# Differential attention on one core: the product with v one slot later behind a projection, a ring of five mixedT buffers, one y1 buffer, large products in other odd slots

## The chip, the cores and the metric

The kernel runs on one core of a Trainium2 chip. The metric is the device time of one execution in microseconds (us); the time before is the median of three runs. Engines: PE is TensorE (matmuls and transposes), DVE VectorE, ACT ScalarE, POOL GpSimd, SP the queue that issues most DMAs.

## What is computed

A post-norm decoder layer on `x` of 8 batch elements × 256 rows × 512: differential attention, then a long convolution, then a gated feed-forward with ternary weights, each followed by a residual sum and a layer norm. Only attention is touched by the change. In the reference it is, for 16 heads of dimension 32:

```python
q1, k1, q2, k2, v = (_heads(x @ w.T) for w in (q1_w, k1_w, q2_w, k2_w, v_w))
a1 = softmax(q1 @ k1.T * scale); a2 = softmax(q2 @ k2.T * scale)
out = (a1 - lam * a2) @ v                      # lam: one value per head
x = layernorm(x + concat_heads(out) @ o_w.T)   # this is y1 below
```

## The kernel before, in words

Five programs, one per engine, run in their written order and are tied by semaphores. Attention is a software pipeline over batch elements: `step(b, par, now)` is called for b = 0 (table row FIRST), 1 to 6 (FULL) and 7 (LAST), then a drain. A step has 16 slots, one per head of batch element b, and in the same slots it projects q and k of element b + 1 (FIRST and FULL) and closes element b - 1 (FULL and LAST): last heads, o product, residual, norm to `y1`, transposes of `y1` into `y1T`, which the convolution reads.

What one head passes through, by engine: PE makes the scores of slot s (`ps_s`); DVE takes `row_max` and makes `neg_bias`; ACT makes the four exponentials (`probs`, with their sums); one slot later DVE takes `inv` of the sums and POOL makes `share` and `ratio`; two slots after the scores DVE mixes the two softmaxes (`mixed`); four slots after them PE transposes `mixed` into `ps_t`, and ACT copies that to `mixedT`. Every four heads PE multiplies `mixedT` with v into `ps_o` (16 matmuls, then two transposes of `inv_spread`): this is called PV. From `ps_o` come `inv_rows` (ACT), `o_whole` (DVE), `o_hi` (ACT) and `o_lo` (POOL), the halves that the o product reads.

PE's order in a slot is: scores; transposes of the head four slots back; in even slots a projection of q or k of the next element (24 matmuls into `ps_p`, f16 halves); in odd slots one large product into `ps_g` (`v_own` or `v_first`, half of the v product each, or half of the o product; 12 matmuls each) or y1 transposes; then PV. There is one `ps_t`, one `ps_p` and one `ps_g`. A projection waits (`qk_lo`) until DVE has subtracted the high half of the projection before, which DVE does in the odd slot between them, behind that slot's `row_max` and `neg_bias`; ACT takes the high half (`qk`) in the even slot. Each transpose into `ps_t` waits for ACT's copy (`mixedT_ready`) of the head before.

DVE's order in a slot is: `row_max`, `inv` of the slot before, `neg_bias`, the low half of `qk` (odd slots), mixing, `o_whole`, statistics, residual, y1, a split of `x` into halves for the next element (`x_halves`). ACT's is: copy of `mixedT`, exponentials, high half of `qk`, `inv_rows`, `o_hi`, copies of v and `y1T`, sums over feed-forward weights (`w_chunk`), x split. POOL's is: ratio of the slot before, `inv_spread`, `o_lo`, and, in the slot of the last statistics, the inverse root of the variance (14 chained small instructions).

Where the closing work stands is set by tables of slots (FULL before: o product 5 and 9, `resid` 6 and 10, statistics 7 and 11, y1 13 and 14, y1 transposes 15 and slot 3 of the next step, the v halves 1 and 13). PV stands at slots 3, 7, 11 and 15, by

```python
(at := lagging(b, par, slot, PV_LAG, now)) is not None and at[1] % PER_BLK == PER_BLK - 1
```

that is: at slot 11 it takes heads 4 to 7, whose last one was transposed in the same slot.

Of the kernel before, what the change touches and what calls it, by code (L numbers as in the profile page):

```python
# [119 lines left out]
def weight_lo(dve, t, staged, i):  # L120
# [5 lines left out]
INV_LAG, SPREAD_LAG, MIX_LAG, TR_LAG, PV_LAG, O_LAG, O_HI_LAG, O_LO_LAG = 1, 2, 2, 4, 4, 5, 5, 5  # L126


V_SECOND, YT_LATE = 1, 3
SUM_SLOTS = (7, 10, 14)  # L130
X_HI_SLOTS, X_LO_SLOTS = (5, 9), (8, 12)
CTX_CHUNKS = 8
CTX_MAX_SLOTS = (0, 1, 2, 4, 5, 6, 8, 9)
# [11 lines left out]
    dict(project=p, close=c, v_first=v, o=o, resid=r, stats=st, y1=y, yT=yt) for p, c, v, o, r, st, y, yt in  # L145
# [27 lines left out]
def attention(nc, t, d):  # L173
# [4 lines left out]
    with ExitStack() as ctx:  # L178
# [21 lines left out]
        mixedT = sb("mixedT", [P, PER_BLK, SB, S], F32)  # L200
        o_hi = sb("o_hi", [P, O_BUFS, S], F16)
# [7 lines left out]
        y1 = sb("y1", [P, 2, SB, D], F32)  # L209
# [41 lines left out]
        ctx_loaded = [sem(f"ctx_loaded{c}") for c in range(3)]  # L251
        ctx_chunk = lambda c: (y1[:, 0], y1[:, 1], resid[:])[c % 3].rearrange("p s n -> p (s n)")
# [21 lines left out]

        @block.sync
        def _(sp):
# [30 lines left out]
            def step(b, par, now):  # L307
# [9 lines left out]
                for blk in range(NBLK):  # L317
# [21 lines left out]
            def drain():  # L339
# [3 lines left out]
                             y1[:, 1, :, :].rearrange("p (o s) n -> p o s n", o=1)).then_inc(y1_stored, 16)  # L343
# [25 lines left out]
        def _(pe):  # L369
# [15 lines left out]
            def step(b, par, now):  # L385
# [3 lines left out]
                for slot in range(H):  # L389
# [35 lines left out]
                    if slot == V_SECOND:  # L425
# [5 lines left out]
                    if slot == YT_LATE and m >= 1:  # L431
                        pe.wait_ge(v_ready, (b + 1) * SB)
                        y1_transposes(m - 1, 1)
# [24 lines left out]
                    if (at := lagging(b, par, slot, PV_LAG, now)) is not None and at[1] % PER_BLK == PER_BLK - 1:  # L458
# [6 lines left out]
                        for kb in range(SB):  # L465
                            for j in range(PER_BLK):
                                h = blk * PER_BLK + j
                                ins = pe.matmul(ps_o[HD * j:HD * j + HD, 0:S], v[:, qp, kb, h * HD:h * HD + HD], mixedT[:, h % PER_BLK, kb, :],
# [20 lines left out]
            def drain():  # L489
# [75 lines left out]
        def _(act):  # L565
# [10 lines left out]

            def y1T_copy(q, k):
# [7 lines left out]
            def step(b, par, now):  # L585
                n, m = b + 1, b - 1
                for slot in range(H):
                    if (at := lagging(b, par, slot, TR_LAG, now)) is not None:
# [3 lines left out]
                        act.copy(mixedT[:, h % PER_BLK, :, :], ps_t[:]).then_inc(mixedT_ready, 1)  # L592
                    if now == FIRST and slot == 0:
                        act.wait_ge(t["w_lo_ready"], 6)
                    act.wait_ge(bias_ready, b * H + slot + 1)
# [15 lines left out]
                    if (at := lagging(b, par, slot, PV_LAG, now)) is not None and at[1] % PER_BLK == PER_BLK - 1:  # L611
                        q, h, _ = at
                        blk = h // PER_BLK

# [993 lines left out]
```

## Time and profile before

| | |
|---|---|
| median of 3 runs | 1070.46 us (1069.33 to 1070.52) |
| profiled execution | 1071.59 us, its span 1069.8 us |
| mean granted clock of TensorE | 0.968 |
| busy in the span | PE 942.7 (88%), DVE 773.5 (72%), ACT 613.4 (57%), POOL 449.4 (42%) |
| FIRST / each FULL step / LAST | 62.44 / 55.69 / 52.25 us |
| granted clock there | 0.88 / 1.00 / 0.87 |

The steps are read from PE's scores of slot 0: they start at 67.61 (FIRST), 130.05, 185.74, 241.42, 297.11, 352.80, 408.49 (FULL) and 464.18 us (LAST); the drain starts at 516.43, and convolution and feed-forward fill the time to 1069.8. In the rows below, a window row gives the stretch, its length, the busy us of each engine with its number of instructions, PE's granted clock, the share of DMA time and GB/s. A wait row gives the engine, what it was about to write and its line, what it waited for, the us in total, how often, and the longest. A timeline row gives the start, the us, engine and line, the operation, what it writes and reads, shapes, and in brackets the idle time ahead of it with what ended it. Matmuls overlap at their ends, so the length of a group on PE is the distance to the next start.

### The profile page before, as it was taken

Reading aid. Unit: us, or ns where it says so; the run is one execution under the profiler, and the core shown is the slowest. Engines: PE = TensorE matmul, PEld = TensorE weight load, DVE = VectorE, ACT = ScalarE, POOL = GpSimd, SP = SyncE. Lnnn points to the kernel's source line nnn. Section 1 sums busy time; section 2 is a strip of 40 time slices with the busy share of each in tenths; the row PEclk is TensorE's granted clock in tenths of the full one; section 3 lists DMA queues with packets and bytes.
Section 4 is the critical chain, followed back from the end, with each engine's and each line's share of the span. In section 5 each row is a group of like instructions: output and inputs, shape, how many; then the busy total and the mean of one; then the engine's idle time right before and its main releaser. Section 6 shows DMA issues by size and latency. Waiting matters only on the chain. (4 is left out here: it accounts for less than half of the span.)

```text
span 1069.8 us, 20397 instructions
## 1 busy us (share of the span) xinstructions
PE 942.7 (88%) x7237; PEld 656.4 (61%) x7237; DVE 773.5 (72%) x1433; ACT 613.4 (57%) x1719; POOL 449.4 (42%) x802
## 2 busy tenths in 40 slices
PE   0767899999999999976678899999999999999995
PEld 0645676777777777754334466666666666666663
DVE  7878789897979797987555667657575765757554
ACT  0547889898998998997467764323322332333121
POOL 0002123232323232333157654847567585756420
PEclk9988999999999999998778999999999999999998
DMA  9689556666676766672068754534554553454000
GB/s 364 192 173 170 105 114 133 114 136 120 120 140 119 139 119 139 116 153 70 23 184 239 223 150 128 131 86 118 146 129 98 125 137 93 113 137 115 21 11 30
DMA packets 70870, 138.35 MB, mean 129 GB/s; under 512 B 5008, under 2 KB 41936, under 8 KB 65392
## 3 DMA queue, kind: packets, MB, share of 16 engines
q1 hardware_dynamic: 70768, 137.04, 54.3%
q8 instruction: 58, 0.95, 0.4%
q14 instruction: 44, 0.36, 0.1%
HBM read 103.38 MB, written 16.86 MB: 112 GB/s over the span
## 5 line engine op out<-in xcount | busy, mean ns | idle before, releaser
L599 ACT ACTIVATE probs<-ps_s,neg_bias 128x256 f32<-128x256 f32 x512 | 236.6, 482 | 46.0 <-DVE neg_bias L806 45.0
L1190 PE MATMUL ps_c<-w_qkv,prod_hi 128*128 128x512 f16 (+3 forms) x1024 | 219.2, 305 | 13.2 <-DVE gated L1404 6.9
L1339 POOL TENSOR_TENSOR prod_lo<-prod,prod_hi 128x1024 f16<-128x1024 f32 x64 | 140.0, 2192 | 145.7 <-ACT prod_hi L1273 120.0
L799 DVE TENSOR_REDUCE row_max<-ps_s 128x4 f32<-128x1024 f32 x128 | 156.3, 1221 | 58.2 <-PE ps_s L396 57.5
L416 PE MATMUL ps_p<-x_halves,w_qkv 128*128 128x256 f16 x1344 | 160.4, 277 | 4.3 <-DVE qk L812 4.3
L1233 PE MATMUL ps_h<-y_hi,w_qkv 128*128 128x256 f16 x704 | 158.4, 273 | 0.0
L1233 PE MATMUL ps_h<-y_lo,w_qkv 128*128 128x256 f16 x704 | 158.4, 273 | 0.0
L1190 PE MATMUL ps_c<-w_qkv,prod_lo 128*128 128x512 f16 (+3 forms) x512 | 149.6, 305 | 0.0
L1190 PEld LDWEIGHTS ps_c<-w_qkv,prod_hi 128*128 128x128 f16 x1024 | 100.3, 99 | 77.7 <-issue 17.1
L416 PEld LDWEIGHTS ps_p<-x_halves,w_qkv 128*128 128x128 f16 x1344 | 133.5, 100 | 21.7 <-DVE qk L812 5.0
L1441 DVE SCALAR_TENSOR_TENSOR g<-h,ffn_scal,ps_h 128x256 f32<-128x256 f32 x88 | 42.0, 477 | 129.8 <-ACT h L1304 129.8
L1304 ACT ACTIVATE h<-ps_h 128x256 f32<-128x256 f32 x88 | 33.7, 383 | 146.6 <-PE ps_h L1233 146.6
L818 DVE SCALAR_TENSOR_TENSOR mixed<-probs,ratio 128x256 f32<-128x256 f32 x252 | 115.9, 501 | 1.5 <-POOL ratio L710 1.5
L599 ACT ACTIVATION_READ_ACCUMULATOR probs<-ps_s,neg_bias 128x1 f32 x512 | 109.2, 213 | 0.0
L707 POOL TENSOR_SCALAR share<-sums,neg_lam 128x2 f32<-128x2 f32 x128 | 41.0, 320 | 162.1 <-ACT probs L599 161.4
L1273 ACT CAST prod_hi<-prod 128x1024 f16<-128x1024 f32 x64 | 66.7, 1043 | 43.4 <-DVE prod L1394 43.4
L396 PE MATMUL ps_s<-stack 96*128 96x256 f16 x512 | 79.4, 278 | 11.4 <-ACT probs L599 7.1
L1394 DVE TENSOR_TENSOR prod<-y1T,qk 128x1024 f32<-128x1024 f32 x64 | 85.3, 1334 | 5.4 <-PEq L178 3.3
L710 POOL TENSOR_TENSOR ratio<-share,inv 128x2 f32<-128x2 f32 x128 | 38.0, 297 | 105.4 <-DVE inv L804 99.4
L592 ACT COPY mixedT<-ps_t 128x512 f32<-128x512 f32 x124 | 75.1, 606 | 7.8 <-PE ps_t L405 6.4
L405 PE MATMUL ps_t<-ident,mixed 128*128 128x128 f32 x496 | 76.0, 276 | 3.7 <-ACT mixedT L592 3.1
L1233 PEld LDWEIGHTS ps_h<-y_hi,w_qkv 128*128 128x128 f16 x704 | 68.9, 98 | 15.4 <-issue 0.8
(207 smaller groups left out, 1688.3 us busy)
## 6 DMA issues: line engine op xcount, KB each, us to landing
stack<-qk SPq DMA_DIRECT2D x84, 256.0 KB, 6.0
x_halves<-in_ctx_gate SPq DMA_DIRECT2D x16, 1024.0 KB, 9.2
xT<-in_ctx_gate SPq DMA_DIRECT2D x16, 1024.0 KB, 7.1
w_chunk<-in_wffn SPq DMA_DIRECT2D x8, 1056.0 KB, 9.9
toeplitz<-filt_halves_dram SPq DMA_DIRECT2D x8, 1024.0 KB
w_qkv<-toeplitz SPq DMA_DIRECT2D x32, 256.0 KB, 4.5
late_pieces<-in_wpieces SPq DMA_DIRECT2D x7, 768.0 KB, 6.4
stack<-in_xT SPq DMA_DIRECT2D x4, 1024.0 KB, 8.9
```

The source lines that it names most:

```text
L396: ins = pe.matmul(ps_s[:, 2 * (slot % 2) + w, s, :], stack[:, blk, j, 0, w, s * P:s * P + P], stack[:, blk, j, 1, w, :], start=True, stop= ...
L405: ins = pe.matmul(ps_t[:, kb, s * P:s * P + P], mixed[:, h % 2, s, kb * P:kb * P + P], ident[:], start=True, stop=True, is_transpose=True, ...
L416: ins = pe.matmul(ps_p[:, i, :], w4(w, w_at + i)[:, c, blk * P:blk * P + P], x[:, 1 - par, c * S:c * S + S], start=(c == 0 and k == 0), st ...
L592: act.copy(mixedT[:, h % PER_BLK, :, :], ps_t[:]).then_inc(mixedT_ready, 1)
L599: ins = act.activation(probs[:, slot % 4, w, s, :], ps_s[:, 2 * (slot % 2) + w, s, :], ACT.Exp, bias=neg_bias[:, slot % 2, w, s:s + 1], sc ...
L799: dve.tensor_reduce(row_max[:, hp], ps_s[:, 2 * hp:2 * hp + 2], AX, ALU.max).then_inc(max_done, 1)
L818: ins = dve.scalar_tensor_tensor(out=mixed[:, h % 2, s, :], in0=probs[:, h % 4, 1, s, :], scalar=ratio[:, h % 4, s:s + 1], in1=probs[:, h ...
L1190: ins = pe.matmul(ps_c[:, n % 2, mb * P:D], x[:, h % 2, cols].rearrange("p g i j -> p (g i j)"), toep[:, h % TOEP_SLOTS, half, 0:D - mb * ...
L1233: ins = pe.matmul(ps_h[:, n % 2, i, :], ternary[:, c, i, kc * P:kc * P + P], x[:, k % 2, kc, :], start=(kc == 0 and half == 0), stop=(kc = ...
L1273: act.copy(prod_hi[:, h % 2, at], prod[:, h % 2, at]).then_inc(hi_ready, 1)
L1339: pool.tensor_tensor(prod_lo[:, h % 2, at], prod[:, h % 2, at], prod_hi[:, h % 2, at], ALU.subtract).then_inc(lo_ready, 1)
L1394: dve.tensor_tensor(prod[:, h % 2, at], y1T[:, at, h * CH:(h + 1) * CH].unsqueeze(3).broadcast_to([P, half_groups, CH, CH]), cols.unsqueez ...
```

## The change

PV stands one slot later, in the even slots 0, 4, 8 and 12, behind that slot's projection; in LAST it stays at 7, 11 and 15 for its own heads. `inv_rows`, `o_whole`, `o_hi` and `o_lo` go with it to the slots 1, 5, 9 and 13, and `inv_rows` stands ahead of the exponentials on ACT. A fifth buffer for `mixedT` is taken from the second `y1` buffer, and `y1` keeps one, so that it is written once its transposes and its store are done. The large products stand in slots 3 (`v_own`), 7 and 11 (o) and 15 (`v_first`). `resid` moves to 8 and 12, statistics to 9 and 13, both y1 operations to slot 15, the y1 transposes and their copies to slots 1 and 5 of the next step. x splits, weight sums and the chunks of context that FIRST loads into the y1 buffers are placed anew.

```diff
-INV_LAG, SPREAD_LAG, MIX_LAG, TR_LAG, PV_LAG, O_LAG, O_HI_LAG, O_LO_LAG = 1, 2, 2, 4, 4, 5, 5, 5
-V_SECOND, YT_LATE = 1, 3
-SUM_SLOTS = (7, 10, 14)
-X_HI_SLOTS, X_LO_SLOTS = (5, 9), (8, 12)
+INV_LAG, SPREAD_LAG, MIX_LAG, TR_LAG, PV_LAG, INV_ROWS_LAG, O_LAG, O_HI_LAG, O_LO_LAG = 1, 2, 2, 4, 4, 5, 5, 5, 5
+YT_LATE = {1: 0, 5: 1}
+SUM_SLOTS = (7, 11, 14)
+X_HI_SLOTS, X_LO_SLOTS = (6, 10), (10, 14)
+CTX_PLACE, CTX_FREE = (0, 1, 2, 0, 1, 2, 0, 2), (0, 0, 0, 1, 2, 3, 4, 6)
...
-    ((True, False, 9, (), (), (), (), ()),
-     (True, True, 13, (5, 9), (6, 10), (7, 11), (13, 14), (15,)),
-     (False, True, None, (5, 7), (6, 8), (7, 9), (11, 12), (13, 15))))
+    ((True, False, {1: 1}, 9, (), (), (), (), ()),
+     (True, True, {3: 1}, 15, (7, 11), (8, 12), (9, 13), (15, 15), ()),
+     (False, True, {3: 1}, None, (7, 9), (8, 10), (9, 11), (13, 13), (14, 15))))
+MIXED_BUFS = PER_BLK + 1
...
+        mixedT_at = lambda q, h: mixedT[:, (q * H + h) % MIXED_BUFS] if (q * H + h) % MIXED_BUFS < PER_BLK else \
+            y1_pair[:, 1, 0, :].rearrange("p (k s) -> p k s", k=SB)
...
+        def closing(b, slot, lag):
+
+            for q in (b, b - 1):
+                h = slot - lag - (1 if q < B - 1 else 0) + (b - q) * H
+                if q >= 0 and 0 <= h < H and h % PER_BLK == PER_BLK - 1:
+                    return q, h, q % 2
+            return None
...
-                    if (at := lagging(b, par, slot, PV_LAG, now)) is not None and at[1] % PER_BLK == PER_BLK - 1:
+                    if (at := closing(b, slot, PV_LAG)) is not None:
...
-            wait(dve, yT_done, (m - 1) * 2)
-            wait(dve, y1_stored, (m - 1) * 16)
+            wait(dve, yT_done, m * 2)
+            wait(dve, y1_stored, m * 16)
```

PE, from the end of a FULL step into the next, before: slots 15 to 2. `ps_s` are scores, `ps_t` transposes of `mixed`, `ps_p` the projection, `ps_g<-ident,y` y1 transposes, `ps_o` PV, `ps_g<-w_qkv,x_halves` half of a v product.

```order
252 L396 MATMUL ps_s<-stack 128x256 x4
253 L405 MATMUL ps_t<-ident,mixed 128x128 x4
254 L380 MATMUL ps_g<-ident,y 128x128 x4
255 L468 MATMUL ps_o<-mixedT,v 32x256 x8
256 L472 MATMUL ps_o<-ident,inv_spread 128x128 x2
257 L396 MATMUL ps_s<-stack 128x256 x4
258 L405 MATMUL ps_t<-ident,mixed 128x128 x4
259 L416 MATMUL ps_p<-x_halves,w_qkv 128x256 x24
260 L396 MATMUL ps_s<-stack 128x256 x4
261 L405 MATMUL ps_t<-ident,mixed 128x128 x4
262 L373 MATMUL ps_g<-w_qkv,x_halves 128x512 x12
```

PE, of the change: slots 0 to 3 of a FULL step.

```order
212 L409 MATMUL ps_s<-stack 128x256 x4
213 L418 MATMUL ps_t<-ident,mixed 128x128 x4
214 L429 MATMUL ps_p<-x_halves,w_qkv 128x256 x24
215 L483 MATMUL ps_o<-mixedT,v 32x256 x8
216 L487 MATMUL ps_o<-ident,inv_spread 128x128 x2
217 L409 MATMUL ps_s<-stack 128x256 x4
218 L418 MATMUL ps_t<-ident,mixed 128x128 x4
219 L393 MATMUL ps_g<-ident,y 128x128 x4
220 L409 MATMUL ps_s<-stack 128x256 x4
221 L418 MATMUL ps_t<-ident,mixed 128x128 x4
222 L429 MATMUL ps_p<-x_halves,w_qkv 128x256 x24
```

PV stood behind the transposes of slot 15, with slot 0's projection after it; now slot 0's projection stands ahead of it, and slot 1 has y1 transposes where half of a v product stood.

DVE, in a FULL step before: the end of slot 12 to slot 14, with what each instruction waits for.

```order
241 L826 SCALAR_TENSOR_TENSOR o_whole<-ps_o,scale,inv_rows 128x256 [waits o_lo_ready,inv_rows_ready]
242 L789 SCALAR_TENSOR_TENSOR x_halves<-xT,scale,x_halves 128x512 [waits v_done,x_hi_ready]
243 L799 TENSOR_REDUCE row_max<-ps_s 128x4 [waits exp_done,scores_done]
...
249 L853 TENSOR_SCALAR y<-resid,moments,rstd 128x512 [waits rstd_chain]
250 L799 TENSOR_REDUCE row_max<-ps_s 128x4 [waits exp_done,scores_done]
...
255 L853 TENSOR_SCALAR y<-resid,moments,rstd 128x512 [waits rstd_chain]
256 L799 TENSOR_REDUCE row_max<-ps_s 128x4 [waits exp_done,scores_done]
```

DVE, of the change: the end of slot 13, then the end of slot 15.

```order
245 L845 SCALAR_TENSOR_TENSOR o_whole<-ps_o,scale,inv_rows 128x256 [waits o_lo_ready,inv_rows_ready]
246 L850 BN_STATS stats<-resid 128x6 [waits resid_done]
247 L863 BN_AGGR moments<-stats 128x2 [waits stats_done]
248 L818 TENSOR_REDUCE row_max<-ps_s 128x4 [waits exp_done,scores_done]
...
258 L837 SCALAR_TENSOR_TENSOR mixed<-probs,ratio 128x256 [waits tr_done,ratio_ready]
259 L837 SCALAR_TENSOR_TENSOR mixed<-probs,ratio 128x256
260 L871 TENSOR_SCALAR y<-resid,moments,rstd 128x512 [waits rstd_chain] x2
261 L818 TENSOR_REDUCE row_max<-ps_s 128x4 [waits exp_done,scores_done]
```

`o_whole` has moved from an even slot into an odd one that also has the statistics, and the two y1 operations stand together ahead of one row maximum, where one stood ahead of each of two.

## Rows read from the trace of the kernel before

**Rows 1.** Windows: one FULL step (columns as told above).

```profile
297.11:352.80 55.69, 51.99 (x450) 40.38 (x448) 48.16 (x102) 50.39 (x173) 16.95 (x54) 1.00 0.66 125
```

**Rows 2.** Waits of PE: one FULL step, FIRST, LAST.

```profile
PE ps_o L468 <- ACT mixedT L592: 3.7, 4, 1.4
...
PE ps_o L468 <- ACT mixedT L592: 5.7, 3, 2.6
...
PE ps_g L445 <- DVE resid L839: 1.1, 1, 1.1
```

**Rows 3.** Timeline of PE, slots 0 to 4 of a FULL step.

```profile
297.11 0.60 PE L396 MATMUL ps_s<-stack 96*128 96x256 f16 x4
...
297.99 2.78 PE L416 MATMUL ps_p<-x_halves,w_qkv 128*128 128x256 f16 x24
...
301.49 2.75 PE L373 MATMUL ps_g<-w_qkv,x_halves 128*128 128x512 f16 x12
304.07 0.60 PE L396 MATMUL ps_s<-stack 96*128 96x256 f16 x4
...
309.38 1.07 PE L468 MATMUL ps_o<-mixedT,v 128*32 128x256 f32 x16 [0.33 <-ACT mixedT L592]
...
310.65 0.60 PE L396 MATMUL ps_s<-stack 96*128 96x256 f16 x4
```

**Rows 4.** Timeline of PE in FIRST, slots 13 and 14.

```profile
119.98 0.60 PE L396 MATMUL ps_s<-stack 96*128 96x256 f16 x4
...
122.71 2.79 PE L416 MATMUL ps_p<-x_halves,w_qkv 128*128 128x256 f16 x24 [0.16 <-DVE qk L812]
```

**Rows 5.** Timeline of DVE and ACT, slot 0 of a FULL step.

```profile
297.75 1.23 DVE L799 TENSOR_REDUCE row_max<-ps_s 128x4 f32<-128x1024 f32 x1 [1.18 <-PE ps_s L396]
...
299.20 0.47 ACT L599 ACTIVATE probs<-ps_s,neg_bias 128x256 f32<-128x256 f32 x1 [0.36 <-DVE neg_bias L806]
```

**Rows 6.** Timeline of DVE in slots 7 and 8, then ACT and PE to slot 11.

```profile
321.76 1.23 DVE L799 TENSOR_REDUCE row_max<-ps_s 128x4 f32<-128x1024 f32 x1 [0.61 <-PE ps_s L396]
...
324.49 0.69 DVE L831 BATCH_NORM_STATS2 stats<-resid 128x6 f32<-128x512 f32 x1
...
325.31 1.20 DVE L799 TENSOR_REDUCE row_max<-ps_s 128x4 f32<-128x1024 f32 x1
...
327.42 0.48 DVE L826 SCALAR_TENSOR_TENSOR o_whole<-ps_o,scale,inv_rows 128x256 f32<-128x256 f32 x1
327.82 0.74 DVE L789 SCALAR_TENSOR_TENSOR x_halves<-xT,scale,x_halves 128x512 f16<-128x512 f32 x1
...
332.07 0.64 ACT L575 ACTIVATE x_halves<-xT 128x512 f16<-128x512 f32 x1
...
333.26 0.47 ACT L599 ACTIVATE probs<-ps_s,neg_bias 128x256 f32<-128x256 f32 x1
...
335.54 0.82 ACT L637 ACTIVATE w_chunk<-w_chunk 128x704 f32<-128x704 f32 x1
...
337.07 1.07 PE L468 MATMUL ps_o<-mixedT,v 128*32 128x256 f32 x16 [1.36 <-ACT mixedT L592]
```

**Rows 7.** Timeline of POOL, ACT and DVE, slots 12 to 14: inverse root, `o_hi`, `o_lo`, mixing.

```profile
339.03 0.22 POOL L84 TENSOR_SCALAR newton<-moments 128x2 f32<-128x2 f32 x1 [2.07 <-DVE moments L844]
...
341.62 0.69 POOL L89 TENSOR_SCALAR newton<-newton 128x2 f32<-128x2 f32 x1
...
342.72 0.44 ACT L621 CAST o_hi<-o_whole 128x256 f16<-128x256 f32 x1
...
343.80 0.29 POOL L707 TENSOR_SCALAR share<-sums,neg_lam 128x2 f32<-128x2 f32 x1
344.33 0.67 POOL L730 TENSOR_TENSOR o_lo<-o_whole,o_hi 128x256 f16<-128x256 f32 x1
344.42 1.26 DVE L818 SCALAR_TENSOR_TENSOR mixed<-probs,ratio 128x256 f32<-128x256 f32 x2
...
346.27 1.21 DVE L799 TENSOR_REDUCE row_max<-ps_s 128x4 f32<-128x1024 f32 x1
```

More of the change, by code:

```diff
@@ L424, in step @@
                         v_product(1 - par, 0)
-                    if slot == V_SECOND:
+                    if slot in now["v_own"]:
                         if now["close"]:
@@ L591, in step @@
                         act.wait_ge(tr_done, q * H + h + 1)
-                        act.copy(mixedT[:, h % PER_BLK, :, :], ps_t[:]).then_inc(mixedT_ready, 1)
+                        if now == FIRST and h == PER_BLK:
+                            act.wait_ge(cmax_done, 5)
+                        act.copy(mixedT_at(q, h), ps_t[:]).then_inc(mixedT_ready, 1)
                     if now == FIRST and slot == 0:
                         act.wait_ge(t["w_lo_ready"], 6)
+                    if (at := closing(b, slot, INV_ROWS_LAG)) is not None:
+                        q, h, _ = at
+                        inverse_rows(q, h // PER_BLK)
                     act.wait_ge(bias_ready, b * H + slot + 1)
@@ L610, in step @@
                         act.copy(qk[:, blk % 2, 0:4:2, w, :], ps_p[:]).then_inc(qk_hi, 1)
-                    if (at := lagging(b, par, slot, PV_LAG, now)) is not None and at[1] % PER_BLK == PER_BLK - 1:
-                        q, h, _ = at
-                        blk = h // PER_BLK
-                        act.wait_ge(pv_done, q * NBLK + blk + 1)
-                        act.copy(inv_rows[:], ps_o[:, S:2 * S]).then_inc(inv_rows_ready, 1)
-                    if (at := lagging(b, par, slot, O_HI_LAG, now)) is not None and at[1] % PER_BLK == PER_BLK - 1:
+                    if (at := closing(b, slot, O_HI_LAG)) is not None:
                         q, h, _ = at
@@ L625, in step @@
                         act.copy(v[:, 1 - par, 0, :], ps_g[:]).then_inc(v_ready, 1)
-                    if slot == V_SECOND:
+                    if slot in now["v_own"]:
                         act.wait_ge(v_done, b * SB + 2)
@@ L631, in step @@
                         y1T_copy(m, k)
-                    if slot == YT_LATE and m >= 1:
-                        y1T_copy(m - 1, 1)
+                    if slot in YT_LATE and m >= 1:
+                        y1T_copy(m - 1, YT_LATE[slot])
                     if now["project"] and slot in SUM_SLOTS:
@@ L645, in copy_mixed @@
                     act.wait_ge(tr_done, last + h + 1)
-                    act.copy(mixedT[:, h % PER_BLK, :, :], src).then_inc(mixedT_ready, 1)
+                    act.copy(mixedT_at(m, h), src).then_inc(mixedT_ready, 1)
                 def o_high(blk):
@@ L725, in step @@
                             .then_inc(inv_spread_ready, 1)
-                    if (at := lagging(b, par, slot, O_LO_LAG, now)) is not None and at[1] % PER_BLK == PER_BLK - 1:
+                    if (at := closing(b, slot, O_LO_LAG)) is not None:
                         q, h, _ = at
@@ L820, in step @@
                         ins.then_inc(mix_done, 1)
-                    if (at := lagging(b, par, slot, O_LAG, now)) is not None and at[1] % PER_BLK == PER_BLK - 1:
+                    if (at := closing(b, slot, O_LAG)) is not None:
                         q, h, _ = at
```

50 lines of the change are left out of this document (28 added, 22 removed).

## The prediction

> **What bounds the kernel now.** I read the windows by stage first. The convolution and feed-forward behind attention keep their code, so only the attention steps count. In a full step TensorE (PE) is busy 51.99 of 55.69 us at a granted clock of 1.00, VectorE (DVE) 48.16 and ScalarE (ACT) 50.39 [rows 1]: PE is the bound, and two engines stand close behind it. The waits come second. In that step the profile lists 3.7 us of PE waiting, all of it PV waiting for ACT's copy of `mixedT`, four times; in FIRST 5.7 us of the same wait, up to 2.6 each; in LAST 1.1 us of the o product on `resid`, among waits of a loop that PE does not fill [rows 2]. Third the timeline of PE, for what a slot costs when nothing is late [rows 3]: scores and transposes .88 (297.11 to 297.99), a projection 2.62 (297.99 to 301.49 less the next slot's .88), a large product 2.58 (301.49 to 304.07), PV with its two transposes 1.27 (309.38 to 310.65), the y1 transposes .44 (half of scores and transposes, eight small matmuls taking .88). A step holds 16 × .88 + 8 × 2.62 + 4 × 2.58 + 4 × 1.27 + 2 × .44 = 51.32. The difference to 55.69, 4.37, is the most that perfect cover can give back per step.
>
> **The wait that is removed.** PV for heads 4-7 stands at slot 11 now, right behind that slot's transposes; it needs the copy of a head whose transposes ended one slot before, and the copy queues behind ACT's exponentials. One slot later, behind a projection of 2.62, the copy has that much longer; the longest wait in a full step is 1.4 [rows 2]. I take all four waits as gone: −4.37 if nothing else is late.
>
> **What takes its place.** PE needs something between two projections. There is one `ps_p`, and a projection waits until DVE has taken the low half of the one before, which it does in the odd slot, behind that slot's row maximum. Every odd slot carried a large product or PV between two projections; now slots 1, 5, 9 and 13 carry neither (1 and 5 the y1 transposes). The trace of before has one such pair: FIRST's slots 13 and 14. Scores start at 119.98, the next projection at 122.71, after a wait on `qk` [rows 4]: 2.73, where PE's own work is 2 × .88 = 1.76. So each quarter of a step (slots 1-4, 5-8, 9-12, 13-16) takes at least 2.73 + 2.62 + .88 + 2.58 + .88 + 2.62 + 1.27 = 13.58, and a step 54.32 instead of 55.69: the gain shrinks to 1.37 a step.
>
> Here a rule speaks against the change. The Trainium skill, Perfetto Trace Analysis, section Matmuls, says that independent matmul groups should rotate through PSUM banks, so that the evacuation of one overlaps the next group's matmuls. `ps_p` and `ps_t` do not rotate, and [rows 4] show what that costs. By the rule followed, a quarter would be 12.61 (13.58 less 2.73 plus 1.76); by the row it is 13.58.
>
> **Quarters 9-12 and 13-16: DVE is late.** Time counts from the scores of slot 9 or 13. The row maximum starts .64 after the scores (297.11 to 297.75), and the exponentials 1.45 after that (299.20) [rows 3, 5]. An odd slot with `stats` takes DVE 3.55 (321.76 to 325.31), and `o_whole`, which now stands in the same slot, .40 more (327.42 to 327.82) [rows 6]. The next row maximum is thus at .64 + 3.55 + .40 = 4.59 and its exponentials at 6.04. From the exponentials of such an even slot to the end of the `mixedT` copy that follows (four exponentials, the copy of `qk`, a sum, `mixedT`) before shows 333.26 to 337.07, 3.81 [rows 6]. So the transposes of slot 12 or 16, which need that copy, start at 9.85. PE would be there at 2.73 + 2.62 + .88 + 2.58 + .44 = 9.25. Behind them come .44, a projection and PV: 9.85 + 4.33 = 14.18. Slot 14 keeps its sum, so the last quarter is 14.18; slot 10 has half an x split in the sum's place, .64 (332.07) for .82 (335.54) [rows 6], .2 shorter: 13.98. Bounds: 13.58, if ACT catches up, and 14.18.
>
> **Quarter 1-4: what both y1 operations in slot 15 cost.** GpSimd (POOL) runs the inverse root in slot 13 behind `o_lo`. After slot 13's scores: `o_whole` ends at about .64 + 2.73 + .40 = 3.8 (321.76 to the statistics at 324.49 is 2.73 [rows 6]), `o_hi` takes .44 (342.72), `o_lo` .67 (344.33) [rows 7]: 4.9, and 5.1 with .1 for each of two hand-overs, an estimate from these; 4.6 if they overlap as neighbouring rows do. From the chain's first instruction to the next head's `share` is 4.77 (339.03 to 343.80), to the mixing that waits for it another .62 (344.42), and from there over one y1 to the next row maximum 1.85 (346.27) [rows 7]. The second y1 is .6 more (1.85 less the 1.26 of the mixing). The row maximum of slot 16 then starts at 5.1 + 4.77 + .62 + 1.85 + .6 = 12.94, its exponentials at 14.39, and the transposes of slot 18 (slot 2 of the next step) at 14.39 + 3.81 − .82 = 17.38, the .82 being the sum, which is not there. They are due at 14.18 + 2.73 − .44 = 16.47. Delay .9, or .4 with `o_lo` at 4.6; I take .8, so 14.4 after a step that has y1, 13.58 in step 1, which follows none. Before, the two operations stood in slots 13 and 14, one behind each mix.
>
> **Edits costed at nothing.** y1 in one buffer: its transposes run in slots 1 and 5, its store follows y1 at once, and the next write is in slot 15, at least two quarters (27 us) later. The store on SP's queue now leaves at the start of the next step, in front of the last loads of `stack`; these are first awaited by the copy of `qk` in slot 4, a quarter (13.6) later. If that cover failed, ACT, and behind it PE, would wait for the difference. The ring of five copies the same bytes to another place. `x_hi`, `x_lo`, sums and context chunks move by a slot on queues that load a step ahead.
>
> **FIRST and LAST.** FIRST has no large product in its later slots, so its loop over ACT and DVE remains when PV stops waiting: between 0 and −5.7, I take −2.5, about one of the two large waits. One PV (1.27) moves from FIRST to step 1, and one from step 6 to LAST; the other steps exchange one for one. LAST: between −1.1 (the wait on `resid` goes) and +2.1 (the late row maximum, .8, and the extra PV, 1.27); I take 0.
>
> **Sum.** Step 1: 13.58 + 13.58 + 13.98 + 14.18 = 55.32. The other five: 14.4 + 13.58 + 13.98 + 14.18 = 56.14. Together 336.0 instead of 6 × 55.69 = 334.1: +1.9. FIRST −2.5, LAST 0: −.6. The profiled execution took 1071.59, its span is 1069.8; that becomes 1071.0 and 1069.2. The median of the runs shown, 1070.46, lies 1.1 under the profiled one; less .6 it is **1069.9 us**.
>
> **Rivals.**
> *Only the handshake stays* (chance .22). DVE and ACT have slack in the trace (DVE 48.16 of 55.69), and may regain in one quarter what they lose in another. Then 24 quarters of 13.58 make 325.9, −8.2; with −3 in FIRST and LAST, 1059.3. Against it: a late row maximum delays the exponentials, and the next odd slot starts late too.
> *All waits go* (.03): 6 × −4.37 = −26.2 and −3: 1041. It needs the 2.73 of [rows 4] not to hold.
> *The inverse root decides, slower* (.22). If head 13's ratio comes later than 5.1 + 4.77 + .6 = 10.5 us after slot 13's scores, everything behind it in slot 15 shifts, once a step in five steps and LAST: .5 to .8 more each gives 3.0 to 4.8 us, so 1072.9 to 1074.7, about 1073.8. For it: one link of the chain took .69 (341.62) where another took .22 (339.03), so it does stretch beside DVE's work [rows 7]. Against it: the 4.77 already holds that. The Trainium skill, SBUF — State Buffer, section on the two separate sides, says that a GpSimd operation and a DVE operation with two SBUF inputs exclude each other for a whole instruction; the mix of 1.26 beside POOL agrees with it [rows 7].
> *Nothing changes* (.03): PV still waits behind the projection: the copies would have to come 2.62 later than now, against waits of at most 1.4. About 1070.5.
>
> **How the numbers follow.** The forecast has .50 and its own range is 1066.3 to 1072.4: 3.6 less if every last quarter is at the floor (.6 × 6), and 2.5 more if FIRST gains nothing. The range for all is 1060 to 1074.5; it leaves out the full gain, half of the first rival's lower side and the end of the slow one, under .2. About .2% (2.1 us) is what a measurement of this kernel can tell from no change. Faster than 1068.3: both fast rivals and .15 of the forecast's .50, together .40. Slower than 1072.6: the slow rival and a tenth of the forecast, .27. Same: .33.
>
> **What would show it.** In the waits of after, PV's own wait should be gone, and in its place PE should wait at `ps_p` on DVE's `qk` in every quarter, near 1 us in the quarters without y1 transposes and .5 with them, and at `ps_t` on `mixedT` in slots 12, 16 and 2. Full steps should read 55.3 for the first and 56.1 for the others; POOL's inverse root should start behind `o_lo`, some 5 us after slot 13's scores. Steps of 54.3 mean the first rival; over 56.6 the slow one. I would be wrong if the handshake were shorter than 2.73, or if ACT, at 50.39 of 55.69, were the real loop.

## The result, and the profile after

The changed kernel takes 1073.76 us (median of 9 runs), the kernel before 1070.46; the ratio is 1.0038, 95% interval 1.0025 to 1.0051. It is slower, by 3.3 us in the medians and 4.1 by the ratio. The forecast was 1069.9, a change too small to tell: the time lies inside the wide range (1060 to 1074.5), outside the forecast's own (1066.3 to 1072.4), and the direction is wrong.

The profiled execution takes 1074.96 us, 1.2 above its median (before 1071.59, 1.1 above); its span is 1073.2, before 1069.8. The stages, from PE's scores of slot 0 as before:

| stretch | before | after | difference |
|---|---|---|---|
| FIRST | 62.44 | 56.90 | -5.54 |
| step 1 | 55.69 | 57.96 | +2.27 |
| steps 2 to 6, each | 55.69 | 55.76 | +.38 for five |
| LAST | 52.25 | 59.20 | +6.95 |
| start, drain, convolution, feed-forward | 621.0 | 620.3 | -.7 |

So the change gains where the pipeline fills (3.27 in FIRST and step 1 together), gives nothing in the full steps, and loses twice the gain where it drains. Step 1 is long in its first slot alone, 7.74 against 5.47 in a later step: PE waits for the copy of `mixedT` there, and the projection runs for a part at the lower clock (granted .69 in the first 4 us of the step). The wait, and behind it the projection, 3.92 where the same one took 2.78 before:

```profile
126.38 1.09 PE L418 MATMUL ps_t<-ident,mixed 128*128 128x128 f32 x4 [1.14 <-ACT mixedT L613]
127.26 3.92 PE L429 MATMUL ps_p<-x_halves,w_qkv 128*128 128x256 f16 x24
```

The windows of the kernel after: step 1, a full step, LAST, and three pieces of LAST (columns as in [rows 1]).

```profile
124.65:182.61 57.96, 54.22 (x440) 39.41 (x441) 47.35 (x106) 49.30 (x171) 15.40 (x49) 0.97 0.62 110
294.14:349.89 55.75, 53.26 (x449) 39.44 (x448) 46.67 (x103) 49.57 (x173) 16.85 (x55) 1.00 0.67 124
461.43:520.63 59.20, 44.84 (x274) 25.87 (x273) 45.02 (x107) 46.66 (x169) 21.49 (x63) 0.78 0.44 107
...
465.43:469.43 4.00, 2.43 (x18) 1.66 (x16) 4.00 (x12) 3.23 (x13) 1.54 (x4) 1.00 0.48 175
469.43:473.43 4.00, 2.15 (x9) 1.40 (x10) 3.67 (x14) 4.00 (x16) 1.47 (x4) 0.68 1.15 126
473.43:477.43 4.00, 4.00 (x11) 1.43 (x10) 2.48 (x7) 2.89 (x12) 0.89 (x3) 0.50 0.28 33
```

The third but last figure of a row is PE's granted clock. In the full step it is 1.00, in LAST .78, and in the last row PE is busy all of 4 us with 11 matmuls at .50. In LAST before it was .87:

```profile
464.18:516.43 52.25, 36.38 (x253) 22.25 (x251) 42.39 (x102) 43.37 (x158) 19.42 (x55) 0.87 0.48 112
```

What these 11 matmuls are is in the timeline of PE: first the v half of LAST before, then after the change the same product, and the ends of the first o half.

```profile
466.52 2.75 PE L373 MATMUL ps_g<-w_qkv,x_halves 128*128 128x512 f16 x12
```

```profile
473.10 5.05 PE L386 MATMUL ps_g<-w_qkv,x_halves 128*128 128x512 f16 x12
477.98 0.60 PE L409 MATMUL ps_s<-stack 96*128 96x256 f16 x4
...
486.99 0.63 PE L460 MATMUL ps_g<-w_out,o_hi 128*128 128x512 f16 x1
...
491.54 0.38 PE L460 MATMUL ps_g<-w_out,o_hi 128*128 128x512 f16 x1
```

Twelve matmuls took 2.75 at the upper level and take 5.05 at the lower (1.2 instead of 2.4 GHz); the o half runs from 486.99 to past 491.54, most of it at .63 a matmul, where the full clock gives .38.

The waits of PE after: the full step, then LAST (to be read beside [rows 2]), and last a row of LAST before.

```profile
PE ps_t L418 <- ACT mixedT L613: 0.9, 3, 0.4
PE ps_p L429 <- DVE qk L831: 0.8, 3, 0.3
PE ps_t L418 <- ACT y L613: 0.7, 2, 0.4
...
PE ps_s L409 <- ACT probs L623: 5.2, 5, 1.4
PE ps_o L483 <- ACT y L613: 2.2, 1, 2.2
...
PE ps_g L460 <- DVE resid L858: 1.5, 1, 1.5
```

```profile
PE ps_s L396 <- ACT probs L599: 6.2, 5, 1.7
```

In the full step PV's 3.7 us of waiting are gone. In their place stand the waits on `mixedT` (two names: one buffer of the ring lies in y1) and on `qk`, 2.4 listed. The timeline of PE in slots 9 and 10 shows how they divide one gap.

```profile
327.05 0.60 PE L409 MATMUL ps_s<-stack 96*128 96x256 f16 x4
...
328.85 0.63 PE L418 MATMUL ps_t<-ident,mixed 128*128 128x128 f32 x4 [0.33 <-ACT y L613]
329.76 2.79 PE L429 MATMUL ps_p<-x_halves,w_qkv 128*128 128x256 f16 x24 [0.28 <-DVE qk L831]
```

From 327.05 to 329.76 are 2.71 where 2.73 was forecast. Quarters of full steps, from the scores of slots 1, 5, 9 and 13: 13.77, 13.68, 14.03 and 14.28; forecast were 14.4, 13.58, 13.98 and 14.18. Only the first is off. Its chain, on POOL and DVE, from slot 13 (scores at 341.08) on:

```profile
346.24 0.22 POOL L84 TENSOR_SCALAR newton<-moments 128x2 f32<-128x2 f32 x1
...
350.89 0.29 POOL L726 TENSOR_SCALAR share<-sums,neg_lam 128x2 f32<-128x2 f32 x1
...
351.50 0.88 DVE L837 SCALAR_TENSOR_TENSOR mixed<-probs,ratio 128x256 f32<-128x256 f32 x2 [1.05 <-POOL ratio L729]
352.30 1.00 DVE L871 TENSOR_SCALAR y<-resid,moments,rstd 128x512 f32<-128x512 f32 x2
353.21 1.22 DVE L818 TENSOR_REDUCE row_max<-ps_s 128x4 f32<-128x1024 f32 x1
```

The inverse root starts 5.16 after slot 13's scores (forecast 5.1) and takes 4.65 (4.77). But mixing and both y1 take 1.71 (351.50 to 353.21) where 2.45 was counted: the mix is .88, not 1.26 (before, POOL's `o_lo` ran beside it; now that is over at 346.15), and both y1 take .91 (352.30 to 353.21), where .66 and .6 were counted. DVE waits 1.05 for the ratio, as said; the row maximum comes at 12.13 instead of 12.94, and that is nearly in time.

### The profile page after: what moved, and what is told of

Same layout as the page of the kernel before. It is cut to its first block and busy times, and to the rows that moved or that the text cites. A ratio compares the mean times of both kernels' runs of the same rounds, so it can differ in the third digit from the quotient of the medians.

```text
span 1073.2 us, 20406 instructions
## 1 busy us (share of the span) xinstructions
PE 954.1 (89%) x7237; PEld 650.7 (61%) x7237; DVE 764.2 (71%) x1433; ACT 609.1 (57%) x1719; POOL 447.3 (42%) x802
## 5 line engine op out<-in xcount | busy, mean ns | idle before, releaser
L623 ACT ACTIVATE probs<-ps_s,neg_bias 128x256 f32<-128x256 f32 x512 | 241.3, 515 | 42.6 <-DVE neg_bias L825 42.6
L1208 PE MATMUL ps_c<-w_qkv,prod_hi 128*128 128x512 f16 (+3 forms) x1024 | 216.8, 302 | 14.1 <-DVE gated L1422 7.6
L623 ACT ACTIVATION_READ_ACCUMULATOR probs<-ps_s,neg_bias 128x1 f32 x512 | 125.5, 245 | 0.0
L837 DVE SCALAR_TENSOR_TENSOR mixed<-probs,ratio 128x256 f32<-128x256 f32 x252 | 111.8, 485 | 6.3 <-POOL ratio L729 6.3
L418 PE MATMUL ps_t<-ident,mixed 128*128 128x128 f32 x496 | 78.6, 282 | 15.8 <-ACT mixedT L613 13.1
L1251 PEld LDWEIGHTS ps_h<-y_lo,w_qkv 128*128 128x128 f16 x704 | 68.9, 98 | 14.4
L418 PEld LDWEIGHTS ps_t<-ident,mixed 128*128 128x128 f32 x496 | 57.4, 144 | 29.2 <-issue 25.6
```

The costliest lines, as they stand in the source:

```text
L418: ins = pe.matmul(ps_t[:, kb, s * P:s * P + P], mixed[:, h % 2, s, kb * P:kb * P + P], ident[:], start=True, stop=True, is_transpose=True, ...
L623: ins = act.activation(probs[:, slot % 4, w, s, :], ps_s[:, 2 * (slot % 2) + w, s, :], ACT.Exp, bias=neg_bias[:, slot % 2, w, s:s + 1], sc ...
L837: ins = dve.scalar_tensor_tensor(out=mixed[:, h % 2, s, :], in0=probs[:, h % 4, 1, s, :], scalar=ratio[:, h % 4, s:s + 1], in1=probs[:, h ...
L1208: ins = pe.matmul(ps_c[:, n % 2, mb * P:D], x[:, h % 2, cols].rearrange("p g i j -> p (g i j)"), toep[:, h % TOEP_SLOTS, half, 0:D - mb * ...
L1251: ins = pe.matmul(ps_h[:, n % 2, i, :], ternary[:, c, i, kc * P:kc * P + P], x[:, k % 2, kc, :], start=(kc == 0 and half == 0), stop=(kc = ...
```

## The experiments

Two theories were set against each other for LAST. C: the v half now comes at slot 3, behind pieces and waits in which the clock falls, and the large products pay double. O: LAST holds more (one PV and its `inv_rows`, `o_whole`, `o_hi`; the y1 transposes and copies of two late halves, where one stood) and its closing work stands two slots later. The stages of each run's profile (e6 and e7 ran once, 1069.72 and 1083.80 us):

| run | FIRST + step 1 | full step | LAST | ratio to before (95%) |
|---|---|---|---|---|
| after | 114.86 | 55.76 | 59.20 | 1.0038 (1.0025 to 1.0051) |
| e1 v half at slot 1 | 114.99 | 55.75 | 56.86 | 1.0008 (.9992 to 1.0023) |
| e2 before, v half at 3 | 116.46 | 55.68 | 55.99 | 1.0021 (.9997 to 1.0044) |
| e3 control for e4 | 114.25 | 55.75 | 58.82 | 1.0034 (1.0020 to 1.0047) |
| e4 matmuls added | 113.30 | 55.75 | 56.46 | 1.0013 (.9997 to 1.0029) |
| e5 LAST's slots of before | 114.48 | 55.74 | 56.32 | 1.0008 (.9995 to 1.0021) |
| e6 statistics at 10 | 111.94 | 55.38 | 59.27 | single run |
| e7 low half first | 114.48 | 57.70 | 59.71 | single run |
| e8 e5 + e6, y1 at 2, 4 | 113.87 | 55.40 | 60.03 | 1.0034 (1.0016 to 1.0052) |
| e9 v half at slot 0 | 114.57 | 55.40 | 60.12 | 1.0029 (1.0015 to 1.0042) |
| e10 y1 through `ps_p` | 112.28 | 55.39 | 56.90 | 1.0006 (.9993 to 1.0018) |
| e11 e10, matmuls added | 114.92 | 55.39 | 56.82 | 1.0000 (.9987 to 1.0014) |
| e12 e1 + e6 + matmuls | 113.55 | 55.41 | 57.70 | .9993 (.9979 to 1.0008) |

FIRST and step 1 differ between executions with the same code (118.13 and, in e2, 116.46 before; 113.30 to 114.99 after), so that their gain lies between 1.5 and 4.8 us; the rest behind LAST varies by as much, while full steps repeat within .05. So effects are read from the stage they belong to.

**e1, the v half of LAST back at slot 1**

```diff
-     (False, True, {3: 1}, None, (7, 9), (8, 10), (9, 11), (13, 13), (14, 15))))
+     (False, True, {1: 1}, None, (7, 9), (8, 10), (9, 11), (13, 13), (14, 15))))
+yt_late = lambda now: YT_LATE if now["project"] else {2: 0, 5: 1}
```

> The changed kernel with one edit in LAST: the second half of its v product back at slot 1 (as before the change), y1 transposes of the element before at slots 2 and 5 instead of 1 and 5. After the change LAST takes 59.20 us (52.25 before), its v product 4.88 at a granted clock of 0.50 and the first half of the o product 4.5. Theory C (the clock): large products of LAST come after four slots of small pieces and waits, and the lower clock doubles them; then the v product at slot 1 should take about 2.6, and LAST lose 2 to 4.5, so 55 to 57, total 1069 to 1071.5. Theory O (the order: closing work two slots later and one more PV in LAST): the v product is not what matters, LAST stays within 1 of 59.2.

LAST falls by 2.34, as theory C has it, and the product runs at the upper level again:

```profile
465.36 2.75 PE L387 MATMUL ps_g<-w_qkv,x_halves 128*128 128x512 f16 x12
...
484.09 0.63 PE L462 MATMUL ps_g<-w_out,o_hi 128*128 128x512 f16 x1
```

The difference of the product alone is 5.05 - 2.75 = 2.30. The o half still starts slow (.63), and 56.86 is still 4.6 above before.

**e2, the kernel before with the v half at slot 3**

```diff
+v_second = lambda now: V_SECOND if now["project"] else 3
+yt_late = lambda now: YT_LATE if now["project"] else 2
-                    if slot == V_SECOND:
+                    if slot == v_second(now):
```

> The kernel before with one edit in LAST: the second half of its v product at slot 3 instead of 1, the late y1 transposes at slot 2. Theory C: the granted clock falls in slots 2 to 5 as it does after the change, the v product takes up to 4.9 instead of 2.6, LAST grows from 52.25 by 2 to 5, total 1072 to 1075. Theory O: LAST stays within 1 of 52.25, total as before.

```profile
472.17 5.00 PE L375 MATMUL ps_g<-w_qkv,x_halves 128*128 128x512 f16 x12 [1.00 <-ACT y1T L585]
```

LAST grows by 3.74: 2.25 in the product, 1.00 in its wait on a copy of `y1T`. Of the change nothing is in this kernel but the product's place, with the late y1 transposes one slot earlier to make room; so the place of one product is enough for it to run at the lower clock.

**e3 and e4, a control and matmuls in LAST's waits**

```diff
-WSUM_SLOT, WALL_SLOT, LIMIT_SLOT = 0, 1, 2
+WSUM_SLOT, WALL_SLOT, LIMIT_SLOT = 0, 5, 6
 # e4 besides:
+                    if now == LAST and slot in PADS:     # {0: 6, 1: 12, 2: 12, 3: 6}
+                        pe.wait_ge(qk_lo, B * PAIRS)
+                        for k in range(PADS[slot]):
+                            pe.matmul(ps_p[:, 0, :], stack[:, 0, k % PER_BLK, 0, 0, 0:P], stack[:, 0, k % PER_BLK, 1, 0, :], start=True, stop=True)
```

> Control for the next kernel: the changed kernel with the sum over the feed-forward weights and the small chain on VectorE behind it (some 1.9 us) moved in LAST from slots 1 and 2 to 5 and 6. Both theories: the row maximum of slot 4 comes about 1.5 earlier, and the later slots lose it again; LAST within 1.5 of 59.2. The clock theory expects the v product still at the low clock (over 4 us).

> The control with 36 matmuls more whose result nothing reads: pieces of scores into the projection's buffer, which LAST does not use, 6, 12, 12 and 6 of them behind slots 0 to 3 (some 0.11 us each at the full clock, 3.9 in all), in places where TensorE waits for ScalarE. Theory C: the clock stays at 1.00 in slots 2 to 4, the v product takes 2.6 instead of 4.9, and LAST is 1 to 3 shorter than in the control though it does more work. Theory O: LAST is as long as in the control or up to 3.9 longer.

The product in the control, then in e4:

```profile
472.02 3.56 PE L386 MATMUL ps_g<-w_qkv,x_halves 128*128 128x512 f16 x12
```

```profile
470.65 2.75 PE L387 MATMUL ps_g<-w_qkv,x_halves 128*128 128x512 f16 x12
```

The window from 8 to 12 us into LAST, control and e4:

```profile
468.36:472.36 4.00, 2.89 (x12) 1.67 (x12) 3.85 (x7) 4.00 (x16) 1.46 (x4) 0.50 1.15 125
```

```profile
467.39:471.39 4.00, 3.08 (x24) 2.06 (x22) 3.86 (x7) 4.00 (x16) 1.47 (x4) 1.00 1.15 127
```

One matmul of the second o half, control and e4:

```profile
494.83 0.63 PE L460 MATMUL ps_g<-w_out,o_lo 128*128 128x512 f16 x1
```

```profile
492.97 0.38 PE L461 MATMUL ps_g<-w_out,o_lo 128*128 128x512 f16 x1
```

With 36 matmuls more LAST is 2.36 shorter than the control, 56.46 against 58.82, and the clock is 1.00 from 4 to 16 us into LAST, where the control has .81, .50 and .84. More work in less time is what theory C says and theory O cannot. But the 2.36 isn't the price of the v half: the control's product took 3.56, not over 4 as expected (it began at the lower clock and ended at the upper), and slot 4 starts only .56 earlier in e4. At slot 10 the difference is 2.24, and the other 1.7 of that is the second o half, which runs mostly at the lower clock in the control (4.29 from start to next scores) and at the upper in e4 (2.60), as it does in the kernel after; why it fell in the control stays open. The Trainium skill, TensorE: Matmul & The Clock Gate, Part 1, says that the slow level is the default and that activity releases it; these two runs agree, with 2.75 for the product behind the added matmuls against 3.56 without them.

**e5, LAST wholly at the slots of before**

```diff
+     (False, True, {1: 1}, None, (5, 7), (6, 8), (7, 9), (11, 12), (13, 15))))
+yt_late = lambda now: YT_LATE if now["project"] else {2: 0, 3: 1}
+                if b == B - 1 and q == B - 2 and slot - lag + H == H - 1:
+                    return q, H - 1, q % 2
```

> The changed kernel with all closing work of LAST at the slots of before the change: v half 1, o 5 and 7, resid 6 and 8, statistics 7 and 9, y1 11 and 12, y1 transposes 13 and 15, the PV of the element before's last heads at slot 3; the late y1 transposes at 2 and 3. FIRST and the full steps stay changed. Theory C: the large products come while the clock is at 1.00, so v and both o halves take 2.6 each, and LAST takes 52.25 plus the PV and the two transposes that now begin it (1.3) plus up to 0.8 of late row maximum: 53.5 to 54.4, total about 1066 to 1068, faster than before. Rival: what LAST lost lies in the late start of VectorE after the step before, which this does not touch; then LAST is 56 or more, total 1069 or more.

Missed: 56.32, the rival's number, though all large products run at the upper level. In the one `ps_g` the first late y1 transposes wait 2.1 for ScalarE's copy of v (the profile names no releaser; that copy ends at 470.44, and they start at 470.54), and the second 1.4 for its copy of the first:

```profile
PE ps_g L398 <- issue: 2.1, 1, 2.1
...
PE ps_g L398 <- ACT y1T L607: 1.4, 1, 1.4
```

So theory C is only a part.

**e6, the first statistics in slot 10**

```diff
-     (True, True, {3: 1}, 15, (7, 11), (8, 12), (9, 13), (15, 15), ()),
+     (True, True, {3: 1}, 15, (7, 11), (8, 12), (10, 13), (15, 15), ()),
```

> The changed kernel with the first statistics of a full step in slot 10 instead of 9, so that VectorE's odd slot 9 is some 0.8 shorter. Theory of the prediction (in quarter 9-12 the row maximum of slot 10 is late, because o_whole and statistics share slot 9): that quarter falls from 14.03 to 13.65, the level of quarter 5-8, a full step from 55.76 to 55.4. Rival: the projection's wait for the low half of qk sets this quarter as well; no change, 55.7.

Right to .04: slots 9 and 13 start at 323.13 and 336.82, so the quarter is 13.69, and the step 55.38.

```profile
323.13 0.60 PE L409 MATMUL ps_s<-stack 96*128 96x256 f16 x4
...
336.82 0.60 PE L409 MATMUL ps_s<-stack 96*128 96x256 f16 x4
```

**e7, the low half of `qk` ahead of the row maximum in slots 1, 5, 9, 13**

```diff
                 for slot in range(H):
+                    low_half(True)      # the block below, for slot % 4 == 1
                     dve.wait_ge(scores_done, b * H + slot + 1)
...
-                    if now["project"] and slot % 2 == 1:
+                    low_half(False)     # for slot % 4 == 3
```

> The changed kernel with VectorE's low half of qk ahead of the row maximum in the odd slots 1, 5, 9 and 13, instead of behind it. Theory H (the projection's wait for the low half sets the floor of 13.68 a quarter): the projection of the next even slot starts up to 0.9 earlier and quarter 5-8 falls below 13.4. Rival (VectorE and ScalarE are a loop of the same length: row maximum, exponentials, copy of mixedT): the row maximum comes 0.6 to 0.9 later, its lateness goes round the loop, and quarters stay at 13.7 or grow, to 14.3 at most; steps 55.8 to 58.

Both theories are partly right. In step 1, which has no y1 ahead of it, the first two quarters take 13.23 and 13.22: the wait for the low half did set 13.68, and in later steps quarter 5-8 falls to 13.46. But later steps take 57.70, and their quarter 1-4 takes 15.71. DVE now stands in front of the row maximum and waits for ScalarE's high half (timeline of DVE in slot 1), and PE's wait on `qk` is replaced by one on `mixedT` (waits of PE in this step):

```profile
247.47 0.69 DVE L819 TENSOR_TENSOR qk<-ps_p,qk 128x512 f16<-128x512 f32 x1 [1.68 <-ACT qk L634]
```

```profile
PE ps_t L418 <- ACT mixedT L613: 3.2, 7, 0.8
```

**e8 and e9, both repairs; the v half at slots 1 and 0**

```diff
 # e8: e5 and e6, with
+yt_late = lambda now: YT_LATE if now["project"] else {2: 0, 4: 1}
 # e9: besides
-     (False, True, {1: 1}, None, (5, 7), (6, 8), (7, 9), (11, 12), (13, 15))))
+     (False, True, {0: 1}, None, (5, 7), (6, 8), (7, 9), (11, 12), (13, 15))))
```

> Both repairs together: first statistics in slot 10, and LAST at the slots of before, now with the late y1 transposes at slots 2 and 4 (at 2 and 3 the second waited 2.1 and 1.4 for ScalarE's copy of the first). Theory: full steps 55.38 as with the first repair alone, LAST 56.3 less some 2, so 54 to 55, total 1063 to 1066.5, faster than before. Rival: the two transposes stood beside other waits, LAST stays at 56, total 1066 to 1068.

> As the kernel before this one, with LAST's v half in slot 0 instead of 1, ahead of the PV that stands there, so that TensorE goes from the full step into a large product at once. Theory C: the granted clock stays at 1.00 through slot 4 (it fell to 0.65 around slot 3 with v in slot 1), LAST another 0.5 to 1.5 shorter. Rival: PV of slot 0 comes 2.6 later and with it o_whole and the chain of the closing work; LAST up to 2 longer.

Both missed: LAST 60.03 and 60.12. The wait of 2.1 ahead of the first y1 half is still there, since it was for the copy of v and not, as expected, for a copy of y1; and the o product of slot 5 now waits for the copy of the second y1 half (waits of e8 in LAST):

```profile
PE ps_g L398 <- issue: 2.1, 1, 2.1
PE ps_g L466 <- issue: 2.0, 1, 2.0
```

In e9 the clock was 1.00 for the first 12 us of LAST, and that bought nothing: its slot 0 takes 7.28, since the v half waits 1.7 there for the copy of the first.

**e10, late y1 transposes through `ps_p`; e11, with matmuls in the waits**

```diff
+                            y1_transposes(m - 1, k, ps_p[:].rearrange("p a n -> p (a n)"))   # LAST, slots 1 and 3
+WSUM_SLOT, WALL_SLOT, LIMIT_SLOT = 0, 5, 6
 # e11 besides, into ps_g:
+PADS = {2: 12, 3: 12, 4: 6}
```

> As e8, but in LAST the two late y1 transposes go through the projection's buffer ps_p, which LAST does not project into, at slots 1 and 3; the sum over the feed-forward weights, which also uses it, moves to slots 5 and 6. In e8 LAST took 60.03: both late transposes and ScalarE's copies of them stood in ps_g between the v half and the o product, and the o product waited 2.0 for it. Theory: what is left of LAST's loss is this queue in ps_g; LAST falls to 53.5 to 56 with the clock at 1.00 until slot 8, total 1063 to 1067. Rival: PV and transposes that begin LAST, and the late row maximum, make it 57 or more whatever buffer they use.

> As e10, with 30 matmuls whose result nothing reads (pieces of scores, into ps_g between the v half and the o product) behind slots 2, 3 and 4 of LAST: 12, 12 and 6, some 3.3 us of work in places where TensorE waits. In e10 the granted clock fell to 0.50 and 0.67 between 12 and 20 us after the start of LAST and LAST took 56.90. Theory: what e10 still loses against 52.25 is partly the clock; it stays at 1.00 there, LAST falls to 54.5 to 56, total 0.5 to 2 less than e10, 1066.5 to 1068.5. Rival: the loop over ScalarE and VectorE sets these slots, PE's speed does not matter: LAST 56.5 to 58.

e10 takes 3.13 off LAST (60.03 to 56.90), but 56.90 is at the rival's edge, not at 53.5 to 56. The queue in `ps_g` is only a part of the 3.13: the o product's wait of 2.0 is gone, and that product ran mostly at the lower clock in e8 (.63 a matmul) and runs at the upper in e10 (.38). In e11 the clock from 16 to 20 us into LAST rises from .67 to 1.00 (and from .50 to .58 in the 4 us ahead of it), and LAST stays where it was, 56.82 (scores of slot 0 at 459.47, drain at 516.29): the rival's side. First a matmul of the o half in e8 and in e10, then the windows of e10 and of e11, then the end of LAST in e11:

```profile
481.23 0.63 PE L466 MATMUL ps_g<-w_out,o_lo 128*128 128x512 f16 x1
```

```profile
476.90 0.38 PE L472 MATMUL ps_g<-w_out,o_lo 128*128 128x512 f16 x1
```

```profile
468.97:472.97 4.00, 3.12 (x23) 1.47 (x22) 1.02 (x4) 3.82 (x15) 1.21 (x3) 0.50 1.03 232
472.97:476.97 4.00, 4.00 (x22) 2.78 (x21) 3.00 (x7) 2.14 (x9) 0.42 (x1) 0.67 0.89 213
```

```profile
471.47:475.47 4.00, 4.00 (x29) 2.46 (x28) 2.22 (x5) 3.93 (x15) 0.99 (x3) 0.58 1.02 232
475.47:479.47 4.00, 4.00 (x37) 3.48 (x35) 2.26 (x6) 1.76 (x6) 0.42 (x1) 1.00 0.73 183
```

```profile
516.29 0.60 PE L531 MATMUL ps_t<-ident,mixed 128*128 128x128 f32 x4
```

**e12, the v half at slot 1, statistics at 10, 54 matmuls in the waits**

```diff
+PADS = {2: 12, 3: 12, 4: 6, 5: 12, 6: 12}      # into ps_p, LAST
-WSUM_SLOT, WALL_SLOT, LIMIT_SLOT = 0, 1, 2
+WSUM_SLOT, WALL_SLOT, LIMIT_SLOT = 0, 8, 9
```

> The changed kernel with first statistics in slot 10, LAST's v half at slot 1 (y1 transposes at 2 and 5), closing work as the change has it (o at 7 and 9), the sum over the feed-forward weights at slots 8 and 9, and 54 such matmuls into ps_p behind slots 2 to 6. Theory: full steps 55.4; v and both o halves at the full clock; LAST 54 to 56, where v at slot 1 alone gave 56.86 and pads alone 56.46; total 1066 to 1068.5. Rival: as for e11, LAST 56.5 or more.

All three large products run at the upper level, and LAST is 57.70, longer than in e1: the rival's side. Of all versions this has the lowest ratio, .9993, whose interval holds 1: no version here is shown to beat the kernel before.

**Where LAST loses its time.** The scores of each slot in the kept traces say more than the whole stage. How much later than before a slot of LAST starts, counted from the scores of its slot 0:

| run | slot 1 | slot 6 | slot 12 | slot 14 | drain |
|---|---|---|---|---|---|
| after (o at 7 and 9, y1 transposes at 14 and 15) | 1.98 | 2.52 | 5.75 | 5.74 | 6.95 |
| e1 (the same, v half at 1) | 1.97 | -.03 | 3.20 | 3.19 | 4.61 |
| e5 (o at 5 and 7, y1 transposes at 13 and 15, as before) | 1.97 | 4.16 | 4.05 | 4.34 | 4.07 |
| e10 (as e5) | 1.97 | 4.61 | 4.49 | 4.49 | 4.65 |
| e11 (as e5) | 1.96 | 4.89 | 4.77 | 4.78 | 4.57 |

Slot 6 stands ahead of both o halves in the first two rows and between them in the others, so it is compared only within a group. In all of them slot 0 costs 1.97: a PV, 1.27, and .7 more, most of it waiting for the copy of `mixedT`. With the closing work at the slots of before, LAST loses nothing more from slot 6 on (e8 and e9 neither: 7.7 and 7.8 at slot 6, 7.8 and 7.9 at the drain). With it two slots later, slots 14 and 15 lose another 1.2 to 1.4 (after, e1, e4, e6), and 1.9 to 2.6 in e12, e3 and e7. And VectorE is late from the first slot: its row maximum of slot 0 starts .63 after the scores before, and 3.32 after them now, behind both y1 operations. First before, then after:

```profile
464.18 0.60 PE L396 MATMUL ps_s<-stack 96*128 96x256 f16 x4
464.81 1.23 DVE L799 TENSOR_REDUCE row_max<-ps_s 128x4 f32<-128x1024 f32 x1 [1.18 <-PE ps_s L396]
```

```profile
461.43 0.60 PE L409 MATMUL ps_s<-stack 96*128 96x256 f16 x4
464.75 1.22 DVE L818 TENSOR_REDUCE row_max<-ps_s 128x4 f32<-128x1024 f32 x1
```

In a full step it is as late (349.89 to 353.21), but there slot 0 has a projection of 2.62 for PE to do meanwhile; LAST projects nothing.

## Why the prediction was wrong

*The removed wait* was right: PV waits no more in a full step. *The handshake on `ps_p`* was right in size (2.73 forecast, 2.71 measured), and e7 shows that it sets 13.68 in step 1's quarters 1-8 and in the later quarters 5-8. *Quarters 9-16* were right (13.98 and 14.18 forecast, 14.03 and 14.28 measured), and e6 shows the cause in quarter 9-12, statistics and `o_whole` in one odd slot; for 13-16 it is argued. So the conclusion for full steps held: the gain of the wait is given back by what takes its place.

*Quarter 1-4* was over-sized: a delay of .8 was taken, .1 measured (13.77 against 13.68). The chain was right up to the ratio; the term "the second y1 is .6 more" and the 1.85 ahead of it, taken from rows beside a busy POOL, were .7 too long together. That is some 3 us less over five steps.

*FIRST* and step 1 were forecast at -2.87 together and gave -3.27, but by luck. FIRST fell by 5.54, nearly the whole 5.7 that PV waited there, where 2.5 was taken; and step 1 took 57.96 where 55.32 was summed, because its slot 0 still waits for `mixedT` and meets the lower clock. The errors, -3.04 and +2.64, all but cancel. So the sum was wrong in four places: FIRST -3.0, step 1 +2.6, the five other steps -1.9, and LAST +6.95; with -.7 in the rest of the kernel that makes the 4 us by which the forecast missed.

*LAST* is the step that failed: "I take 0", between -1.1 and +2.1. It measured +6.95. Three things in it were left out or taken too low. The first is the granted clock. I moved the v half from slot 1 to slot 3 on paper and left its duration at 2.58, the price of a full step at clock 1.00, though the table of before gave .87 for LAST. e1 (-2.34, 2.30 of it in the product) and e2 (+3.74, 2.25 in the product) show that this product's place costs about 2.3; e4 against e3 shows that the clock costs LAST time at two products, not the price of this one.

The second is the closing work two slots later, which I didn't cost: 1.2 in slots 14 and 15. The five versions with that work at the slots of before lose nothing there, the others 1.2 to 2.6. Moving it back gained only .54 on balance (e5 against e1), since it then costs more in the slots before 6.

The third is how LAST begins. I counted the extra PV, 1.27 on PE, and for the late row maximum .8, which is what the sum has left of it in a full step, behind a projection. In LAST the row maximum comes 2.7 later than before with no projection over it, two late y1 halves share `ps_g` with v and o, and DVE is busy 45.02 instead of 42.39 and ACT 46.66 instead of 43.37. e5, e9, e10, e11 and e12, whose large products ran fast, still have LAST at 56.3 to 60.1, and in the first four all of that loss is there by slot 6. So some 4 us do not hang on the clock of the large products. Of these 4 the place is shown, slots 0 to 5, and 1.97 in slot 0; how the late VectorE, the queue in `ps_g` and the lower clock of the small pieces share the rest stays open. The wait of PE on `probs` doesn't speak for a longer loop: it was 6.2 in LAST before and is 5.2 after. No run put the two y1 operations back into two slots, which would have tested the late start.

None of the rivals was this one. The slow rival named the right total, 1073.8, by the inverse root, and that chain was on time: its number is luck.

## What to carry to other kernels

A stage delayed by one slot in a steady loop costs nothing there if it is covered, but the work does not disappear: it comes out at the drain, where less covers it, and there every engine's share of it has to be counted, not only that of the engine whose wait was removed. A lateness that a steady step hides behind other work is to be priced in full in the step that lacks that work. A large product that is moved behind small pieces and waits is to be priced at the granted clock of its new place. And when a wait of a single buffer is removed, look which single buffer is next: here `ps_p` gave back two thirds of the gain (3.0 of the 4.37 summed, by a gap forecast at 2.73 and measured at 2.71). A stage is to be compared slot by slot: two stages whose errors cancel, and a loss that is there by slot 6, don't show in a total.

## What the runs showed of the hardware

The same 12 matmuls took 2.75 in slot 1 of LAST (e1) and 5.05 in slot 3, in the same kernel but for that place and the y1 transposes that made room. Ahead of the slow one PE was busy 2.43 and 2.15 of 4 us in two windows, and the granted clock was 1.00 and then .68. Adding 36 matmuls that nothing reads shortened a kernel's stage by 2.36 us (e4 against e3), only .56 of it by the slot behind the product that they stood ahead of; adding 30 where the large products were fast already shortened it by .08 (e11 against e10). The two mixes of a slot took VectorE 1.26 in a row with POOL's `o_lo` beside them and .88 in one without it.
